# Two stages of a four-layer kernel merged into one order of work, and two channel norms made inside the expert stages before them

**Profile.** How to read it: one execution, slowest core, us unless ns; L and a number is a source line. 1 busy time by engine, 2 the same in 40 slices (tenths; PEclk the granted TensorE clock), 3 DMA queues, 4 the chain that set the end, 5 groups by cost and what they waited for, 6 DMA issues and landing times. The chain is left out here.

```text
span 1689.9 us, 32327 instructions
## 1 busy us (share of the span) xinstructions
PE 1395.1 (83%) x10140; PEld 1296.6 (77%) x10140; DVE 955.4 (57%) x2602; ACT 790.8 (47%) x2198; POOL 527.4 (31%) x707
## 2 busy tenths in 40 slices
PE   3799989999997999917799998889656988359990
PEld 2799989999996999904589997889635964359990
DVE  7655557888456335526655556343257766745662
ACT  4211124444247777707444445476346643545550
POOL 2300017777243455350000002234320000346645
PEclk7899999999998999958899999989867989679995
DMA  6100001111303534310000000023203320024542
GB/s 230 56 1 1 1 8 26 27 27 27 118 28 101 164 114 110 81 47 1 1 1 0 1 1 12 23 79 103 61 15 61 62 75 0 25 85 136 138 130 71
DMA packets 102526, 95.01 MB, mean 56 GB/s; under 512 B 12616, under 2 KB 94164, under 8 KB 100960
## 3 DMA queue, kind: packets, MB, share of 16 engines
q1 hardware_dynamic: 90080, 64.27, 12.5%
q0 software_dynamic: 12288, 28.73, 6.4%
HBM read 46.42 MB, written 36.70 MB: 49 GB/s over the span
## 5 line engine op out<-in xcount | busy, mean ns | idle before, releaser
L1281 POOL DMA_INDIRECT slots<-U,m_slot_at x180 | 175.4, 975 | 377.7 <-DVE m_slot_at L1196 203.7
L1022 PE MATMUL m_pre<-m_xg,m_own 128*128 128x128 f32 x1888 | 256.0, 280 | 16.6 <-ACT m_h L1112 8.6
L1022 PEld LDWEIGHTS m_pre<-m_xg,m_own 128*128 128x128 f32 x1888 | 235.0, 196 | 20.1 <-issue 18.2
L1112 ACT ACTIVATE m_h<-m_pre,m_own 128x128 f32<-128x128 f32 x572 | 163.6, 373 | 61.3 <-PE m_pre L1022 61.1
L1538 PE MATMUL at_mixed<-at_v,at_probs 128*128 128x130 f32 x1296 | 178.2, 277 | 3.1 <-DVE at_normed L1636 2.3
L1538 PEld LDWEIGHTS at_mixed<-at_v,at_probs 128*128 128x128 f32 x1296 | 173.5, 192 | 7.6 <-ACT at_probs L1600 3.6
L1600 ACT ACTIVATE at_probs<-at_scores 128x384 f32<-128x384 f32 x216 | 105.0, 490 | 145.8 <-PE at_scores L1554 144.7
L1613 DVE TENSOR_REDUCE at_peaks<-at_sampled 128x1 f32<-128x512 f32 (+1 forms) x180 | 113.0, 636 | 57.8 <-PE at_sampled L1521 57.4
L1290 POOL DMA_INDIRECT U<-results,m_slot_at x108 | 103.4, 957 | 123.1 <-DMA results<-m_y 68.4
L1034 PE MATMUL m_out<-out_a,m_h 128*128 x744 | 99.9, 278 | 0.2 <-issue 0.2
L1049 PE MATMUL m_turned<-params_sb,U 128*128 128x128 f32 x108 | 23.0, 333 | 90.6 <-DVE U L1266 67.5
(11 more groups left out here) (384 smaller groups left out, 3456.3 us busy)
## 6 DMA issues: line engine op xcount, KB each, us to landing
m_x_in<-slots SPq DMA_DIRECT2D x62, 256.0 KB, 3.9
results<-m_y SPq DMA_DIRECT2D x62, 256.0 KB, 2.5
slots<-zeros SPq DMA_DIRECT2D x3, 2048.0 KB, 15.7
l_queries<-l_parts SPq DMA_DIRECT2D x256, 18.0 KB, 1.9
slots<-U,m_slot_at POOLq DMA_INDIRECT x180, 2.2
dc_down_high<-dc_f_high POOLq DMA_DIRECT2D x8, 312.0 KB, 5.4
dc_down_low<-dc_f_low POOLq DMA_DIRECT2D x8, 312.0 KB, 8.9
X<-in_x SPq DMA_DIRECT2D x4, 576.0 KB, 5.3
```

The source lines that it names most:

```text
L1022: last = pe.matmul(pre[n % 2][:, c * 128:(c + 1) * 128], own[n % RING][:, c * 128:(c + 1) * 128], xg[n % RING][:, :], start=True, stop=True)
L1112: last = act.activation(h[n % HELD][:, c * 128:(c + 1) * 128], pre[n % 2][:, c * 128:(c + 1) * 128], act_func, bias=own[n % RING][:, HID + ...
L1281: pool.indirect_dma_start(slots[b], bass.IndirectOffsetOnAxis(ap=slot_at[b][k][:, n:n + 1], axis=0), tokens[b][:, n, :], None).then_inc(la ...
```

**Timings so far.**

| what | value |
| --- | --- |
| median of 3 runs | 1692.45 us (1691.99 to 1696.12) |
| the profiled execution, its span | 1691.7 us, 1689.9 us |
| busy share of the span: TensorE, VectorE, ScalarE, GpSimd | 83%, 57%, 47%, 31% |
| 740 to 770 us, end of the first gathers: TensorE busy, granted clock | 9.94 of 30 us, 0.54 |
| 770 to 790 us, `layer_norm` after them | 11.90 of 20 us, 0.83 |
| 1205 to 1240 us, end of the second gathers | 9.97 of 35 us, 0.64 |
| 1240 to 1262 us, `layer_norm` after them | 14.85 of 22 us, 0.72 |
| 1262 to 1290 us, start of `convolved_tail` | 12.76 of 28 us, 0.70 |
| 1290 to 1390 us, mostly `convolved_tail` | 90.49 of 100 us, 0.95 |
| 1390 to 1440 us, `pruned` | 38.49 of 50 us, 0.97 |

**Reference program.**

```python
x = x + L0_conv(ln_c(x));  t = tokens(x);  t = t + L0_ffn(ln_t(t))   # 8 experts, top 2
x = x + L1_conv(ln_c(x));  t = tokens(x);  t = t + L1_ffn(ln_t(t))   # attention; 8 experts, top 1
x = x + L2_conv(ln_c(x));  t = tokens(x);  t = t + L2_ffn(ln_t(t))   # adaptive conv; binary product
x = x + L3_conv(ln_c(x));  t = tokens(x);  t = t + L3_ffn(ln_t(t))   # below; 8 gated experts, top 2

def ln_c(v, eps=1e-06):                       # over the 128 channels of each pixel
    m, s = mean(v, axis=1), var(v, axis=1)
    return (v - m) / sqrt(s + eps)

def L3_conv(x):
    h = depthwise_conv3x3(x) + dw_b
    h = relu(bn1(h));  h = where(amax(abs(h), (2, 3)) < 4.0, 0, h)     # per image and channel
    h = relu(bn2(conv1x1(h, pw_w) + pw_b))
    return where(amax(abs(h), (2, 3)) < 0.001, 0, h)
```

**Change tried.** The two `layer_norm` stages are gone. `mixture` takes `next_eps` and, when it is given, joins further programs to its tensor, scalar and vector programs: for each of the 12 tiles of X, once the gathered results are added to it, a product with a centring matrix (identity less 1/128) gives turned and centred rows, ScalarE squares and sums them and takes the root, VectorE inverts and multiplies, TensorE turns back, ScalarE copies into U. The programs use the expert loop's PSUM banks behind its last expert. `pruned` is gone too: its depthwise taps, thresholds and pointwise product are programs of `convolved_tail`, with a new `PLAN`; the VectorE taps run in three thirds of an image in place of two halves, and the fifth and sixth depthwise tiles of TensorE stand before and after the first pointwise product. The load of the last experts' weights (3 MB) moves from `pruned` to the start of the last expert stage.

```diff
+    def join(self, *programs):
+        for number, program in enumerate(programs):
+            self.advance(100 + number, program)
...
+    experts_end = expert_at[parts - 1] + tiles * COST
+    norm = {}
+    centring_ready, centred_rows, spread_ready, rooted, inverted, normed, norm_turned, norm_stored = map(
+        s.sem, ("centring_ready", "centred_rows", "spread_ready", "rooted", "inverted", "normed", "norm_turned", "norm_stored"))
+    def centred_at(n):
+        behind_experts = experts_end + 4.0 + 1.9 * n
+        if n // TP < parts - 1:
+            return behind_experts
+        return max(behind_experts, fetched_at(n // TP, n % TP + 2) + 4.5)
+    def of_tile(tensor, n):
+        return tensor[:, n * CH:(n + 1) * CH]
+    def norm_tensor(pe):
+        def centre():
+            for n in range(NT):
+                yield centred_at(n)
+                if n == 0:
+                    pe.wait_ge(centring_ready, 1)
+                    pe.wait_ge(h_ready, parts * tiles)
+                    pe.wait_ge(xg_ready, parts * tiles)
+                pe.wait_ge(added, n + 1)
+                if n >= 2:
+                    pe.wait_ge(normed, n - 1)
+                    pe.wait_ge(spread_ready, n - 1)
+                for j in range(CH):
+                    last = pe.matmul(pre[n % 2][:, j * C:(j + 1) * C], chunk(X, n * CH + j), norm["centring"][:, :], start=True, stop=True)
+                last.then_inc(centred_rows, 1)
+        def backs():
+            for n in range(NT):
+                yield centred_at(n) + 3.5
+                pe.wait_ge(normed, n + 1)
+                if n >= 2:
+                    pe.wait_ge(norm_stored, n - 1)
+                for j in range(CH):
+                    last = pe.transpose(x_turned[n % 2][:, j * 128:(j + 1) * 128], norm["normed"][n % 2][:, j, :], P("identity"))
+                last.then_inc(norm_turned, 1)
+        return centre(), backs()
+    def norm_scalar(act):
+        def squares():
+            for n in range(NT):
+                yield centred_at(n) + 0.8
+                if n == 0:
+                    act.preload_act_table(ACT.Sqrt)
+                act.wait_ge(centred_rows, n + 1)
+                if n >= 1:
+                    act.wait_ge(spread_ready, n)
+                for j in range(CH):
+                    last = act.activation(norm["square"][:, j, :], pre[n % 2][:, j * C:(j + 1) * C], ACT.Square,
+                                          accum_out=norm["spread"][:, n * CH + j:n * CH + j + 1])
+                last.then_inc(spread_ready, 1)
+        def roots():
+            for n in range(NT):
+                yield centred_at(n) + 2.3
+                act.wait_ge(spread_ready, n + 1)
+                act.activation(of_tile(norm["root"], n), of_tile(norm["spread"], n), ACT.Sqrt, bias=norm["eps"][:, :], scale=1.0 / C).then_inc(rooted, 1)
+        def outs():
+            for n in range(NT):
+                yield centred_at(n) + 4.4
+                act.wait_ge(norm_turned, n + 1)
+                act.activation(tile(room, n), rows48(x_turned[n % 2][:, 0:T]), ACT.Copy).then_inc(norm_stored, 1)
+        return squares(), roots(), outs()
+    def norm_vector(dve):
+        def constants():
+            yield experts_end - 10.0
+            dve.memset(norm["eps"][:, :], next_eps)
+            dve.tensor_scalar(norm["centring"][:, :], P("identity"), 1.0 / C, None, ALU.subtract).then_inc(centring_ready, 1)
+        def inverses():
+            for n in range(NT):
+                yield centred_at(n) + 2.6
+                dve.wait_ge(rooted, n + 1)
+                dve.reciprocal(of_tile(norm["inverse"], n), of_tile(norm["root"], n)).then_inc(inverted, 1)
+        def products():
+            for n in range(NT):
+                yield centred_at(n) + 2.9
+                dve.wait_ge(inverted, n + 1)
+                if n >= 2:
+                    dve.wait_ge(norm_turned, n - 1)
+                dve.tensor_tensor(norm["normed"][n % 2][:, :, :], pre[n % 2][:, 0:T].rearrange("p (n c) -> p n c", c=C),
+                                  along(of_tile(norm["inverse"], n), C), ALU.mult).then_inc(normed, 1)
+        return constants(), inverses(), products()
...
+            if next_eps is not None:
+                norm.update(centring=s.sb("centring", [128, C]), eps=s.sb("eps", [128, 1]), square=s.sb("square", [128, CH, C]),
+                            normed=[s.sb(f"normed{u}", [128, CH, C]) for u in range(2)])
+                norm.update((n, s.sb(f"norm_{n}", [128, NC])) for n in ("spread", "root", "inverse"))
+                engines.tensor.join(*norm_tensor(nc.tensor))
+                engines.scalar.join(*norm_scalar(nc.scalar))
+                engines.vector.join(*norm_vector(nc.vector))
...
+            def depthwise():
+                for i in range(TB):
+                    yield at["depthwise"][i]
+                    if i == 0:
+                        pe.wait_ge(diagonal_ready, 1)
+                        pe.wait_ge(borders_ready, 1)
+                    pe.wait_ge(stored[1], min(TB + i + 2, NT))
+                    if i < 2:
+                        pe.wait_ge(conv_used, NT - 1 + i)
+                    else:
+                        pe.wait_ge(dw_used, i - 1)
+                    for tap in range(9):
+                        row = PW + i * TR + tap // 3
+                        last = pe.matmul(rows48(conv[i % 2][:, 0:T]), padded.diagonal[:, tap, :], padded.XP[:, row:row + TR, tap % 3:tap % 3 + W],
+                                         start=tap == 0, stop=tap == 8)
+                    last.then_inc(dw_ready, 1)
+            def mixing():
+                for t in range(NT):
+                    yield at["mixed"][t]
+                    if t % TB == 0:
+                        pe.wait_ge(of_mix_ready, t // TB + 1)
+                    if t == 1:
+                        pe.wait_ge(y_ready, NT)
+                    if t >= 2:
+                        pe.wait_ge(mixed_used, t - 1)
+                    pe.matmul(rows48(mixed_bank(t)[:, 0:T]), of_mix[:, t // TB, :], tile(H1, t), start=True, stop=True).then_inc(mixed_ready, 1)
+            return Programs(features(), convolution(), depthwise(), mixing(), quantiser(), centre(0), backs(0), centre(1), backs(1))
...
+            def spreads_first():
+                for k in range(3):
+                    yield at["spread_first"][k]
+                    if k == 0:
+                        act.wait_ge(affine_ready, 1)
+                    act.wait_ge(acc_ready, k + 1)
+                    act.activation(third(H1, k), third(acc, k), ACT.Relu, bias=padded.shift[:, 0:1], scale=padded.gain[:, 0:1]).then_inc(acc_used, 1)
+            def spreads():
+                for i in range(TB):
+                    yield at["spread"][i]
+                    act.wait_ge(dw_ready, i + 1)
+                    act.activation(tile(H1, TB + i), rows48(conv[i % 2][:, 0:T]), ACT.Relu, bias=padded.shift[:, 0:1],
+                                   scale=padded.gain[:, 0:1]).then_inc(dw_used, 1)
+            def finishes():
+                for t in range(NT):
+                    yield at["mixed_used"][t]
+                    act.wait_ge(mixed_ready, t + 1)
+                    act.activation(tile(H1, t), rows48(mixed_bank(t)[:, 0:T]), ACT.Relu, bias=padded.shift[:, 1:2], scale=padded.gain[:, 1:2]).then_inc(mixed_used, 1)
...
+            def gathers():
+                link = Chain(dve, gather_step)
+                for k in range(3):
+                    first, end = k * H // 3, (k + 1) * H // 3
+                    for tap in range(9):
+                        yield at["gather"][k][tap]
+                        x = padded.XP[:, first + tap // 3:end + tap // 3, tap % 3:tap % 3 + W]
+                        if tap == 0:
+                            if k == 0:
+                                dve.wait_ge(conv_ready, TB)
+                                dve.wait_ge(borders_ready, 1)
+                            dve.wait_ge(stored[1], min(2 * k + 3, TB))
+                            link(dve.tensor_scalar(third(acc, k), x, P("dw_w", width=1), None, ALU.mult))
+                            continue
+                        done = dve.scalar_tensor_tensor(third(acc, k), x, P("dw_w", first=tap, width=1), third(acc, k), ALU.mult, ALU.add)
+                        if tap < 8:
+                            link(done)
+                    done.then_inc(acc_ready, 1)
+            def peaks_of(m):
+                link = Chain(dve, (choice_step, constant_step)[m])
+                for t in range(NT):
+                    b = t // TB
+                    yield at["peaks"][m][t]
+                    if m == 1:
+                        dve.wait_ge(mixed_used, t + 1)
+                    elif b == 0:
+                        dve.wait_ge(acc_used, t // 2 + 1)
+                    else:
+                        dve.wait_ge(dw_used, t - TB + 1)
```

(96 more changed lines are left out.)

128 lines of the change are left out of this document (4 added, 124 removed), and 9 rows, old and new, of the table PLAN.

**Estimate beforehand.** Stages follow strictly, so work between the last gathered tile and the next stage, or between tail stages, sets the end. Gains 14 + 15 + 17 = 46 us, 1692 - 46 = 1646 us; range 1632 to 1662.

**Effect.** Faster: a run takes 2.8% less time than it did.

The changed kernel takes 1645.36 us (median of 8 runs, 1643.43 to 1648.99) against 1692.22 us of the kernel before beside it (8 runs, 1691.41 to 1696.12): 46.9 us less, a ratio of 0.972 with a 95% interval of 0.971 to 0.9731.

What follows compares the result with a forecast made beforehand.

Steps and rivals of the forecast that it cites:

- The first norm: Last turn of gathered rows to attention, 28.7 us: tiles normalised during gathers save about 17 us, net gain 14.
- The clock given back at the attention's start: Attention begins on TensorE at the gathers' granted clock of 0.54, not warmed by the norm: 2 to 3 us lost.
- The second norm: Last addition to the tail's first sum, 25 us: one chain and a stage change, 9 us, remain; gain 15.
- The merged tail: Depthwise stage, 60.4 us: VectorE's taps disappear beside TensorE's, about 10 us of idle time filled, 43 left; gain 17.
- The way to a slower kernel: VectorE's 24 long taps delay each of 24 norm tiles by 2 us or more: about 1697 us; chance of slower 0.02.
- The moved weight load: Load of the last experts' weights, moved earlier: over 40 us before its use, so it costs nothing.

**Why the prediction was right.**

The kernel went from 1692.2 to 1645.4 us; the prediction said 1646, with 1632 to 1662 as its range. The main cause of the gain: work that stood in stages of its own on the path was moved beside work that was already going on. With the two norms alone moved, the kernel took 1657.9 us (35.5 us less); with the tail alone merged, 1678.2 us (15.2 us less); the spans of the two profiles lose 48.3 us together, that of the whole change 47.7. The trace shows it: behind the last turn of gathered rows, where the old stages had all twelve tiles, two are still to be centred at each place. Point by point:

- **The first norm, said to give 17 us less 2 to 3 for a cold clock.** 28.7 us between the last turn of gathered rows and the attention's first product became 11.6: 17.1 us. The prediction left 10.8 us there, one tile's chain of some 6 us and a change of stage of 4.8. The trace has 0.7 us of turn, 4.3 us for the last tile but one, which the prediction had not counted, 4.5 us for the last one, and 2.1 us of idle TensorE at the change of stage. The uncounted tile and the two shorter terms nearly cancel.
- **The clock given back at the attention's start.** This term was wrong: nothing was given back. The attention's first four matrix instructions took 2.90 us before and after, while in other places of this kernel two such instructions take 0.91 us at full clock and 1.65 at half, and from there to the last turn of the second gathers are 452.1 and 451.7 us. The attention began at the lower clock in the old kernel too, behind the old norm.
- **The second norm, said to leave 9 us and to give 15.** 26.4 us became 9.7, a gain of 16.7, less 1.1 us because the tail's first products now meet a slower clock (from the tail's first sum to the adaptive convolution 22.0 before and 23.1 us after; 23.1 with the norms alone moved, 22.0 with the tail alone merged). The net 15.6 is the term. What remained is 0.7 us of turn, 3.3 for the last tile but one, which again wasn't counted, 3.9 for the last and 1.9 of change of stage, 9.7 where the prediction had 9.
- **The merged tail, said to give 17.** It gave 14.6 us in the whole change and 13.9 alone. The mechanism was right: TensorE's own depthwise taps set the new end. With eight of nine of them left out (31 us of work) the time fell by 17.5 us, and with seven of nine of VectorE's taps left out (21 us of work, in a stretch where VectorE is 98% busy) it did not move: 1645.0 us. What was mis-sized is how much of the taps would fill idle time. From the first product of the adaptive convolution the old first stage of the tail took 94.2 us and the merged tail takes 139.9, so the rest is 45.7 us where the prediction had 42 to 43. It is made of 34.9 us of depthwise tiles (six of 5.81; counted as 38, at 6.4 each), 16.0 us of pointwise products, thresholds, final addition and change of stage (0.64 for the first product and 15.4 from the end of the last depthwise tile; counted as 14), less 5.2 us filled, where 10 were counted; the prediction's own terms, 38, 10, 4 and -10, add to 42, not to its 43. Not all of the 14.6 us is filled time. The 6.4 us of a depthwise tile was read from five tiles in 32.10 us, and these began at the lower clock in the old stage:

```profile
1380.00:1390.00 10.00, 10.00 (x23) 5.62 (x24) 9.75 (x8) 1.72 (x2) 0.00 (x0) 0.72 0.84 315
```

  A granted clock of 0.72 over these 10 us of the kernel before (busy us and instructions of five engines, then the clock), 1.00 in the merged tail. All six tiles took 37.9 us before and take 34.9 now: 3.0 us. The stretches in which TensorE waited before its two groups of pointwise products, 4.2 and 2.1 us, are gone: 6.3 us. The 5.2 us filled are the rest but for rounding.
- **The way to a slower kernel**, VectorE's long taps standing before the inverses and products that TensorE waits for, 2 us for each of 24 tiles: with seven of nine of those taps left out the time is the same (1645.0 us), so they delay nothing on the path. TensorE has other pieces written between a norm's product and the turn that needs it: it is busy 20.0 of the 20 us in which VectorE is 98% busy.
- **The moved weight load**, said to cost nothing: from the last expert stage's first product to the end are 249.7 us before and 249.6 after.

The sum was 14 + 15 + 17 = 46 and came out as 17.1 + 15.6 + 14.6 = 47.3 by the trace, so that the total came within 1 us of the measured time is in part luck: one term was too small by 3.1 us and one too large by 2.4.

What stays open: no run has the new way of making the norm as a stage of its own, so that it is the overlap that gains, and not the other arithmetic, rests on the order of work in the trace and on an estimate from its pace (some 23 us for twelve tiles with a change of stage, where the old stage took 22.4). The tail's remaining 140 us could be shorter or not in another order; only the two kinds of taps were varied. The run that reordered the last tiles' norms gained 1.0 us, inside the spread of both kernels, so whether its 1.85 us in the trace is worth having wasn't settled.

**What to carry to other kernels.**

Much of a stage that stands between two others can be won when its work can be done tile by tile behind a transfer that is already being waited for; what was left here were two tiles' chains and one change of stage, 10 to 12 us of 26 to 29. Merging two stages that both load the same engine gives what that engine had idle, and what it lost at the start of the second stage: here 5.2 us of its work went into gaps of a stage where it is 94% busy and more, 6.3 us of waits and 3.0 us of a start at the lower clock went away, and 34.9 us of depthwise taps stayed to be done. Before a trace's stretch is used as a size, compare the granted clock there with another execution: here one window at 0.50 instead of 0.83 was 4 us of a 47 us effect.

**What the runs showed of the hardware that was not expected.**

- One program met two clocks at the same place: 0.50 and 0.83 granted at 1215 to 1230 us in two executions, a thin stretch in which TensorE waits for gathers in between (and 0.86 to 0.87 in the profiles of the kernel with the norms alone and of the two with taps left out, which have the same norms). The serial chain (centre, squares, root, product, turn back) went from 3.3 to 4.29 us a tile with it, past the 3.8 us in which the gathers deliver one, and the tail began 3.9 us later behind the last turn.
- Taking work from TensorE made the rest of its work slower: with eight of nine depthwise taps out, the granted clock fell from 1.00 to 0.53 at 1350 to 1360 us, and a pair of instructions (one product) of 0.81 us took 1.49.
- A depthwise product in fp32 costs 0.65 us (5.81 us for nine) where one of the adaptive convolution in fp32r, of the same 384 columns, starts every 0.175 us: 3.7 times.

```profile
1330.39 0.34 PE L1965 MATMUL dc_conv<-dc_down_high,dc_filters_high 128*128 128x384 f32 x1
1330.56 0.34 PE L1965 MATMUL dc_conv<-dc_down_low,dc_filters_high 128*128 128x384 f32 x1
```

  The Trainium skill, page "FP8 and Floating Point Precision", section "TensorE Precision Notes", gives four passes for true FP32; the trace comes near it with 3.7 times, and what makes the difference no run here shows. These six tiles are 35 of the 140 us.
